# Causal attention scores moved from full-array matmuls to 64 x 64 quarters of TensorE

**Trace summary.** One profiled execution on the slowest core, in us unless ns is written; L12 is line 12 of the kernel. 1 busy time (PEld: TensorE's weight loads), 2 busy tenths in 40 slices (PEclk: granted clock), 3 DMA queues, 4 the chain that ended last, 5 costly groups with the idle time before them and its releaser, 6 DMA issues.

```text
span 769.9 us, 12947 instructions
## 1 busy us (share of the span) xinstructions
PE 561.3 (73%) x3944; PEld 362.7 (47%) x3979; DVE 445.5 (58%) x1149; ACT 311.8 (40%) x495; POOL 254.5 (33%) x257
## 2 busy tenths in 40 slices
PE   0766125576567557999999999997746499969993
PEld 0433124243333223666666666664635256636562
DVE  5676888899687558667667667641854112212221
ACT  1655002643335431455555555564212134424441
POOL 1343950463247652000000000000227767742322
PEclk9898558788978778899999999999955799979998
DMA  7000600000014651143343443203102222221110
GB/s 193 0 0 1 255 5 1 0 1 1 0 42 91 130 170 61 19 64 48 60 62 47 58 63 46 42 3 114 52 17 63 66 83 82 65 62 47 57 45 7
DMA packets 55463, 42.79 MB, mean 56 GB/s; under 512 B 6384, under 2 KB 52851, under 8 KB 54657
## 3 DMA queue, kind: packets, MB, share of 16 engines
q1 hardware_dynamic: 49568, 34.39, 20.2%
q0 software_dynamic: 3264, 6.32, 2.3%
q10 hardware_dynamic: 2592, 1.61, 0.7%
HBM read 24.44 MB, written 17.99 MB: 55 GB/s over the span
## 4 chain that ended last, share of the span: by engine, by line
PE 43%; issue 17%; DVE 14%; POOL 13%; ACT 7%; SPq 2%; DMA 2%; DVEq 1%; POOLq 0%; ACTq 0%
PE ps L1311 8%; PE ps L1215 6%; PE ps L1201 5%; PE ps L1327 4%; ACT mix L701 3%; PE ps L1181 3%; POOL XR L514 3%; POOL sorted_in L537 3%; POOL sorted_res L537 2%; PE ps L1225 2%; DVE xs L819 2%; PE ps L1107 2%; PE ps L1178 2%; POOL rv L496 2%; SPq L392 2%
## 5 line engine op out<-in xcount | busy, mean ns | idle before, releaser
L960 DVE TENSOR_REDUCE M<-ps 128x2 f32<-128x512 f32 (+1 forms) x192 | 129.4, 686 | 49.0 <-PE ps L1173 25.2
L701 ACT ACTIVATE mix<-ps 128x1024 f32<-128x1024 f32 x96 | 97.5, 1024 | 81.9 <-PE ps L1201 81.5
L1063 DVE TENSOR_TENSOR gv<-tr,ps 128x512 f32<-128x512 f32 x38 | 26.1, 687 | 115.8 <-ACT tr L737 115.8
L1311 PE MATMUL ps<-stack_q,stack_k 128*128 x152 | 80.4, 654 | 10.4 <-ACT stack_k L731 10.3
L1094 PE MATMUL ps<-ident,xs 128*128 128x128 f32 x128 | 24.6, 326 | 81.8 <-DVE xs L819 76.6
L527 POOL COPY Vx<-V 128x128 f32 (+1 forms) x32 | 8.4, 294 | 210.7 <-PE ps L1215 210.7
L1201 PE MATMUL ps<-stack_q,stack_k 128*128 128x128 bf16 (+1 forms) x512 | 70.4, 246 | 1.2 <-issue 0.3
L1215 PE MATMUL ps<-mix,Vx 128*32 128x128 f32 (+1 forms) x1024 | 61.5, 335 | 7.4 <-ACT mix L701 6.7
L1142 PE MATMUL ps<-ga,W_qk 128*128 128x512 f32 x64 | 44.4, 856 | 26.2 <-DVE mix L930 22.1
L1094 PEld LDWEIGHTS ps<-ident,xs 128*128 128x128 f32 x128 | 17.3, 167 | 91.8 <-issue 90.7
L566 POOL DMA_INDIRECT out<-stack_k x38 | 37.5, 987 | 67.0 <-DVE stack_k L1072 61.9
(11 more groups left out here) (157 smaller groups left out, 1199.4 us busy)
## 6 DMA issues: line engine op xcount, KB each, us to landing
qk_parts<-Y SPq DMA_DIRECT2D x16, 384.0 KB, 3.0
stack_q<-qk_parts SPq DMA_DIRECT2D x96, 64.0 KB
stack_k<-qk_parts SPq DMA_DIRECT2D x96, 64.0 KB
sorted_res<-stack_q SPq DMA_DIRECT2D x2, 1225.5 KB, 9.2
stack_k<-sorted_res SPq DMA_DIRECT2D x38, 64.5 KB, 1.9
sorted_in<-stack_q SPq DMA_DIRECT2D x2, 1216.0 KB, 6.8
stack_k<-sorted_in SPq DMA_DIRECT2D x38, 64.0 KB, 2.1
X<-in_x SPq DMA_DIRECT2D x8, 256.0 KB, 7.6
```

The lines of the kernel that those rows point to most:

```text
L701: nc.scalar.activation(Pt[:, g % 2, :].rearrange("p (k n) -> p k n", k=2), ps[:, 2 + 2 * (g % 2):4 + 2 * (g % 2), :], ACT.Exp, scale=SCALE ...
L960: dve.tensor_reduce(to, src, AX_X, ALU.max).then_inc(s_max.sem, 1)
L1311: ins = pe.matmul(ps[:, 1 + 2 * n + u % 2, :], hT[:, u % 2, :], W_up[:, ds(e * 2 + n * FF, FF)], start=True, stop=True)
```

**Starting point.**

| | us |
|---|---|
| kernel, median of 3 runs | 771.46 (764.68 to 775.28) |
| span of the profiled execution (12947 instructions) | 769.9 |
| TensorE matmuls busy | 561.3 (73%) |
| VectorE busy | 445.5 (58%) |
| ScalarE busy | 311.8 (40%) |
| GpSimd busy | 254.5 (33%) |

**Computes.**

```python
qkv = h @ attn_w                       # h: layernorm and a causal convolution over three tokens
q, k, v = jnp.split(qkv, 3, axis=-1)   # each reshaped to B, T, n_head=16, D=8
q = q * cos + _rotate_half(q) * sin
k = k * cos + _rotate_half(k) * sin
scores = jnp.einsum('bqhd,bkhd->bhqk', q, k) / jnp.sqrt(jnp.float32(D))
scores = jnp.where(causal, scores, jnp.float32(-1e+30))
p = jax.nn.softmax(scores, axis=-1)
y = jnp.einsum('bhqk,bkhd->bqhd', p, v).reshape(B, T, C)
return y @ proj_w
```

**Patch.** Nothing of what is computed changes. The 16 heads are dealt to two halves of the rows: partitions 0 to 63 hold the stacks of eight heads, partitions 64 to 127 those of the other eight. A score matmul contracts over 48 rows (50 in the turned scores) and writes 64 partitions, so it sits on one quarter of the array. Queries are cut in blocks of 64, and only key blocks up to the diagonal are computed, so a plain tile has 64, 128, 192 or 256 columns per head. A step has 12 plain and 12 turned tiles of one PSUM bank each. In every position the plain tile lies in one row half and the turned tile in the other: the mask matmuls of the plain tile come first, then those of the turned one, then all score matmuls of the plain tile (alternating between the two column halves), then those of the turned tile. Plain and turned scores have three PSUM banks each in place of two and four, and the exponential takes one bank of 512 columns at a time, into six slots. The parts are stored to DRAM in the six combinations that a stack needs, which doubles the bytes, in 12 DMAs of 512 byte rows per chunk where there were 2; a stack is then loaded in 4 DMAs with rows of 4 KB where there were 12 with rows of 512 bytes. The rows of the maxima take 8 small DMAs where there were 2. The weights of the experts get buffers of their own. The loops over the sequences, hardware loops before on the engines, are written out in full. Value heads, projection rows and rotation tables are permuted to match.

```diff
+HG = H // 2
+QB = 64
+NQB = T // QB
+COMBOS = ((0, 3), (3, 2), (5, 1))
+ROWS = 48
+MAX_ROW = 48
...
-GROUPS = ((0, 0, 4), (0, 4, 4), (1, 0, 8), (0, 8, 4), (0, 12, 4), (1, 8, 8))
-NG = len(GROUPS)
-NS = 12
+S_TILES = tuple((i, t, r) for i, n in ((3, 2), (2, 2), (1, 1), (0, 1)) for t in range(n) for r in range(2))
+ST_TILES = tuple((kb, t, r) for kb, t in ((0, 0), (0, 1), (1, 0), (0, 2), (0, 3), (1, 1)) for r in (1, 0))
+NS = len(S_TILES)
+NT_ = len(ST_TILES)
+NG = NT_ // 2
+S_BANKS, ST_BANKS, P_SLOTS = 3, 3, 6
+ONES_2 = 1.0019378662109375
+def nth(sig, m):
+    return 2 * sig.per + m + 1
...
-    qk_dram = nc.dram_tensor("qk_parts", [2, 3, P, TOK], BF16, kind="Internal").ap()
+    qk_dram = nc.dram_tensor("qk_parts", [2, B, 6, P, T], BF16, kind="Internal").ap()
...
-        masks = sb("masks", [P, 2, P])
-        masks_b = sb("masks_b", [P, 2, 4, P], BF16)
+        masks = sb("masks", [P, 3 * QB])
+        masks_b = sb("masks_b", [P, 4, 3 * QB], BF16)
...
-        stack_q = sb("stack_q", [P, LANES * H * T // 2])
-        QS = stack_q[:].bitcast(BF16).rearrange("p (l h t) -> p l h t", l=LANES, h=H)
-        W_up = stack_q[:, 0:E * 2 * FF]
-        W_down = stack_q[:, E * 2 * FF:E * 3 * FF]
-        stack_k = sb("stack_k", [P, LANES * H * T // 2])
-        KS = stack_k[:].bitcast(BF16).rearrange("p (l h t) -> p l h t", l=LANES, h=H)
+        stack_q = sb("stack_q", [P, LANES * HG * T // 2])
+        QS = stack_q[:].bitcast(BF16).rearrange("p (l h t) -> p l h t", l=LANES, h=HG)
+        stack_k = sb("stack_k", [P, LANES * HG * T // 2])
+        KS = stack_k[:].bitcast(BF16).rearrange("p (l h t) -> p l h t", l=LANES, h=HG)
+        W_up_t = sb("W_up", [P, E * 2 * FF])
+        W_up = W_up_t[:]
+        W_down_t = sb("W_down", [P, E * FF])
+        W_down = W_down_t[:]
         Vx = sb("Vx", [P, 2, 2, H, 32])
-        Pt = mix[:].rearrange("p u n t -> p (u n t)")[:, 0:2048].rearrange("p (u n) -> p u n", u=2)
-        M = sb("M", [P, 2, 2, H])
-        mp = hp[:].rearrange("p u s t -> p (u s t)").bitcast(BF16)[0:H, 0:LANES * 2 * T].rearrange(
-            "h (l r t) -> h l r t", l=LANES, r=2)
+        Pt = mix[:].rearrange("p u n t -> p (u n) t")
+        M = sb("M", [P, 2, 2 * NQB * 4])
+        mp = sb("mp", [2 * NQB * 4, LANES, 2, P], BF16)
...
-                    sp.dma_start(qk_dram[n, :, :, ds(c * CH, CH)].rearrange("a p t -> p a t"),
-                                 kq[:, u, n, :, :]).then_inc(s_st.sems[u], 16)
+                    for q in range(SPC):
+                        for x, (k0, m) in enumerate(COMBOS):
+                            part = kq[:, u, n, x:x + 1, q * T:(q + 1) * T].to_broadcast([P, m, T]) if n == 0 \
+                                else kq[:, u, n, 0:m, q * T:(q + 1) * T]
+                            sp.dma_start(qk_dram[n, c * SPC + q, k0:k0 + m].rearrange("a p t -> p a t"), part)\
+                              .then_inc(s_st.sems[u], 16)
...
-                for n, (dst, split) in enumerate(((QS, Q_PART), (KS, K_PART))):
-                    for k, part in enumerate(split):
+                for n, dst in enumerate((QS, KS)):
+                    for r in range(2):
                         sp.dma_start(
-                            dst[D * k:D * (k + 1), u, :, :],
-                            qk_dram[n, part, :, ds(b * T, T)].rearrange("(h d) t -> d h t", d=D),
+                            dst[QB * r:QB * r + ROWS, u, :, :].rearrange("p h t -> p (h t)"),
+                            qk_dram[n, b].rearrange("k p t -> (k p) t").rearrange("(k r h) t -> k r (h t)", r=2, h=HG)[:, r, :],
                         ).then_inc(s_ldst.sems[u], 16)
...
+                    for x in range(2):
+                        row = QB * r + MAX_ROW + x
+                        for c in range(2):
+                            sp.dma_start(
+                                QS[row:row + 1, u, 4 * c:4 * c + 4, :].rearrange("o s t -> o (s t)"),
+                                mp[16 * r:16 * r + 16, u, x, QB * c:QB * c + QB]).then_inc(s_mrow.sems[u], 16)
...
+            for s in range(2, B + 2):
+                if LANES <= s < B:
+                    load_stack(s, s % LANES, s // LANES)
+                max_rows(s - 2, (s - 2) % LANES, (s - 2) // LANES)
...
+            def attend(b):
+                for n in range(NT_):
+                    act.wait_ge(s_ST.sem, s_ST.done(b, n + 1))
+                    m = b * NT_ + n
+                    if n % 2 == 0 and m >= P_SLOTS:
+                        act.wait_ge(s_pv.sem, nth(s_pv, (m - P_SLOTS) // 2))
+                    nc.scalar.activation(Pt[:, m % P_SLOTS, :], ps[:, S_BANKS + m % ST_BANKS, :], ACT.Exp,
                                          scale=SCALE).then_inc(s_exp.sem, 1)
-                    if g in (3, 5):
-                        half = 0 if g == 3 else 1
+                    if n in (7, 11):
+                        half = 0 if n == 7 else 1
                         act.wait_ge(s_pv.sem, s_pv.done(b, 3 * half + 3))
                         act.wait_ge(s_yT.sem, s_yT.done(b, half - 1))
                         nc.scalar.copy(yr[:, half, :], ps[:, 6, :]).then_inc(s_yr.sem, 1)
-            run_steps(act, B, attend, 2)
+            for b in range(B):
+                attend(b)
...
+                i, t, r = S_TILES[n]
+                heads = 2 if i >= 2 else 4
                 dve.wait_ge(s_S.sem, s_S.done(b, n + 1))
                 if n == 0:
                     dve.wait_ge(s_mT.sem, s_mT.freed(b))
-                if n < 4:
-                    to, src = M[:, u, 0, 4 * n:4 * n + 4], ps[:, n % 2, :].rearrange("p (h k) -> p h k", h=4)
-                else:
-                    h = 2 * (n - 4)
-                    to, src = M[:, u, 1, h:h + 2], ps[:, n % 2, :].rearrange("p (h k) -> p h k", h=2)
+                w = (i + 1) * QB
+                to = M[:, u, 16 * r:16 * r + 16].rearrange("p (s i) -> p s i", i=NQB)[:, 2 * t:2 * t + heads, i]
+                src = ps[:, (b * NS + n) % S_BANKS, 0:heads * w].rearrange("p (h k) -> p h k", h=heads)
                 dve.tensor_reduce(to, src, AX_X, ALU.max).then_inc(s_max.sem, 1)
...
+            def score_tiles(b, b2, n):
+                plain, turned = b < B, 0 <= b2 < B
+                if plain:
+                    i, t, r = S_TILES[n]
+                    lane, m = b % LANES, b * NS + n
+                    heads, w = (2 if i >= 2 else 4), (i + 1) * QB
+                    at = QB * r
+                    rows = slice(at, at + ROWS)
+                    bank = ps[:, m % S_BANKS, :]
+                    if m >= S_BANKS:
+                        pe.wait_ge(s_max.sem, nth(s_max, m - S_BANKS))
+                    for c in range(2):
+                        o = bank[QB * c:QB * c + QB, 0:heads * w].rearrange("p (h k) -> p h k", h=heads)
+                        pe.matmul(o[:, :, w - QB:w], ident_b[at:at + QB, at:at + QB], masks_b[at:at + QB, 0:heads, 0:QB],
+                                  start=True, stop=False, skip_group_check=True)
+                if turned:
+                    kb, t2, r2 = ST_TILES[n]
+                    lane2, m2 = b2 % LANES, b2 * NT_ + n
+                    heads2, w2 = (4, P) if kb else (2, T)
+                    at2 = QB * r2
+                    rows2 = slice(at2, at2 + MAX_ROW + 2)
+                    bank2 = ps[:, S_BANKS + m2 % ST_BANKS, :]
+                    if m2 >= ST_BANKS:
+                        pe.wait_ge(s_exp.sem, nth(s_exp, m2 - ST_BANKS))
+                    for c in range(2):
+                        o = bank2[QB * c:QB * c + QB, :].rearrange("p (h k) -> p h k", h=heads2)
+                        pe.matmul(o[:, :, 0:QB * (c + 1)], ident_b[at2:at2 + QB, at2:at2 + QB],
+                                  masks_b[at2:at2 + QB, 0:heads2, QB * (2 - c):3 * QB],
+                                  start=True, stop=False, skip_group_check=True)
+                if plain:
+                    for k in range(heads):
+                        for c in range(2):
+                            g = 4 * c + 2 * t + k
+                            ins = pe.matmul(bank[QB * c:QB * c + QB, k * w:(k + 1) * w],
+                                            QS[rows, lane, g, i * QB:(i + 1) * QB], KS[rows, lane, g, 0:w],
+                                            start=False, stop=True, skip_group_check=True)
+                    ins.then_inc(s_S.sem, 1)
+                if turned:
+                    for k in range(heads2):
+                        for c in range(2):
+                            g = heads2 * t2 + k
+                            k0 = kb * P + c * QB
+                            ins = pe.matmul(bank2[QB * c:QB * c + QB, k * w2 + c * QB:(k + 1) * w2],
+                                            KS[rows2, lane2, g, k0:k0 + QB], QS[rows2, lane2, g, k0:T],
+                                            start=False, stop=True, skip_group_check=True)
+                    ins.then_inc(s_ST.sem, 1)
+            def weigh(b, g):
+                kb, t, _ = ST_TILES[2 * g]
```

(146 more changed lines are left out.)

24 lines of the change are left out of this document (1 added, 23 removed).

**Estimate beforehand.** The prediction took TensorE in the attention stage as the bound: sixteen sequences saving 3.0 us each, 48 us, against 6 us more in stage D, so 771 - 48 + 6 is 729 us, 8 in 10 between 700 and 768.

**Effect.** Faster: a run takes 10.7% less time than it did.

The changed kernel takes 687.57 us (median of 4 runs, 686.78 to 695.36) where the kernel before takes 770.5 us: a ratio of 0.893, 95% interval 0.887 to 0.900, or 83 us less.

A forecast was written before the change was run, and what follows sets the result against it.

The forecast's parts named there:

- What bounds the stage: Attention stage: TensorE sets the pace, busy 19.40 of 20 us at full clock, and still does at 11.4 us a sequence.
- The overlap of the row halves: Attention scores on TensorE: row halves overlap only at tile boundaries, perhaps 0.3 us; scores 6.3 us a sequence, 2.5 less.
- The table load: ScalarE's hardware loop in the attention reloads its table, 1.28 us per two sequences; unrolling saves about 0.5 us a sequence.
- The rest of the step: Attention outside the scores: 5.1 us a sequence, left by a pace of 11.4 us with 6.3 us of scores.
- Stage D: Stores in stage D double in bytes, in shorter rows, with DMA share already 0.61: a cost of 6 us.
- The fills: GpSimd's first fills of buffers, ahead of the first store of stage D: not counted in the prediction.
- The way to the other side: Attention scores: quarters do not overlap, 13.2 us a sequence, kernel about 840 us; slower by over 2% given 0.09.

**Why the forecast had the direction right and the size too small.**

The kernel became 83 us faster, where 42 us were forecast (729 us, range 700 to 768). The main cause of the measured outcome is the attention stage: its pace fell from 14.43 to 10.26 us a sequence, and the stage from 245.7 to 185.3 us, 60 of the 83 us. Almost all of the faster pace is in the scores, which took 9.25 us a sequence before and take 5.13 now. Another 21 us came from the stages ahead of the attention, where the forecast had put a loss of 6.

Three steps of the forecast failed, with about the same weight. Of the roughly 42 us between forecast and measurement, 12 lie in the attention (60 gained, 48 forecast), 15 in stage D (9 gained, a loss of 6 forecast), 12 ahead of the first store (forecast as nothing), and 2 behind the attention.

**What bounds the stage: right.** TensorE set the pace before and is still the fullest engine after, 9.79 of 10.26 us, at a full clock.

**The overlap of the row halves was mis-sized: scores forecast at 6.3 us a sequence, measured 5.1.** The forecast counted columns at 0.43 ns with the two column halves side by side, and let the two row halves overlap only where one tile ends, 0.3 us, because TensorE was thought to take its queue in order. That step failed. The trace shows turned matmuls at 345.84 us while plain ones that precede them in the program start as late as 346.00. With the plain and the turned tile put in the same row half, and nothing else changed, a sequence took 11.09 us in place of 10.26, its scores 6.06 us in place of 5.13, and the kernel 710.6 us in place of 687.6 (the total from two runs 10 us apart, with a lower clock at the start of the attention; the pace is the clean measure). With the matmuls of the two tiles issued in turns the kernel kept its 10.26 us a sequence and took 690 us.

So at least 0.8 of the 4.2 us gained per sequence are the overlap of row halves; at least, because even with both tiles in one half the matmuls of the next position, in the other half, started early. The larger part, from 9.25 to 6.06 us of scores, has no experiment of its own. It goes with fewer columns, 20480 in a row before and 15360 on each column half after, since the key blocks above the diagonal are no longer computed. By an estimate from the price before (9.25 us for 20480 columns, 0.45 ns each) these 5120 columns are 2.3 us. The column halves must overlap for that, and they do: their 30720 columns took 6.06 us, 0.20 ns each. What gave the other 0.9 us was not told apart; the new division of the PSUM banks and the loops of TensorE and VectorE written out were not tried alone.

**The table load was over-sized: forecast 0.5 us a sequence, measured 0.18.** The kernel before with only ScalarE's loop written out lost six of seven table loads of 1.28 us, but gained 0.18 us a sequence; its total was 0.4% lower, with an interval that reaches no change. A load on the chain of waits was taken at nearly its full length (0.64 us a sequence); most of it fell into time that was free.

**The rest of the step: right by luck.** Outside the scores the changed kernel spends 10.26 - 5.13, 5.1 us a sequence on value products, transposes and waits, and the forecast of 11.4 with 6.3 of scores left 5.1 too. But the forecast came to it from 5.6 us before (14.4 less 8.8 of scores) by taking off 0.5 for the table load. In the trace the scores before take 9.06 and 9.45 us in turns, 9.25 in the mean, and leave 5.2 us: the rest hardly fell. Scores that were 0.45 us too short before made up for a table load that was priced too high.

**Stage D: wrong sign.** A cost of 6 us was forecast because the stored bytes double. The stage became 9 us shorter, 57.7 in place of 66.7 us. Loads and stores share one DMA queue. Before, the loads of the first stacks in rows of 512 bytes held it 14.5 us between two stores, and ScalarE waited 16.7 us in the stage for buffers to be stored; with rows of 4 KB the loads hold it 3.7 us, and ScalarE waits 7.0. Over all seven kernels that were profiled the stage is 50 to 53 us plus that wait (57.7 and 7.0, 62.1 and 12.2, 66.7 and 16.7, 70.6 and 20.7 among them; 66.7 and 70.6 come from kernels that are alike in this stage, so single profiles of it can differ by 4 us). With the first loads alone put back into rows of 512 bytes (16 DMAs for two sequences, where the kernel before had 24) the wait grew from 7.0 to 12.2 us and the stage to 62.1, about half of the way back; the other half was not tried. The doubled stores do seem to cost something, later: from the first copy of values to the second the changed kernel takes 26.7 us, 6.2 more than two of its sequences, where the kernel before took 31.0, 2.1 more than two, and TensorE waits 4.1 us there for a row of maxima behind the stores on the queue. The lower clock of this stretch (0.61 against 0.86) can have a part in it. That was read from the traces and not tried by itself.

**The fills were overlooked: 12 us, put at nothing.** The diff halved the stacks and wrote the ones two to a float32 value, so GpSimd's fills shrank from about 30 to 13 us. They look like idle time of GpSimd, but VectorE stood behind them: 10.47 us (a group of four operations) and 10.46 us (one) before, 7.21 us (a group of four) after. With the fills made as long as before, and nothing else, VectorE stood for 7.22, 6.70 and 6.92 us, and stage D began at 225.8 us, as in the kernel before (227.0) and not as in the changed one (214.6). The Trainium skill, "SBUF — State Buffer", section "SBUF: two separate sides", calls the port that the two engines share "an exclusive lock, not a bandwidth split"; the operations that end with the fill, at 106.7 us, agree. A TENSOR_TENSOR beside the same fill did not wait (0.19 us), so not every operation of VectorE meets it.

**The way to the other side** (quarters that do not overlap, 13.2 us of scores, 840 us) is refuted by the 5.1 us.

The stages behind the attention, which the experiments left alone, take 228 to 234 us, and the time goes with the granted clock: 228.1 and 228.3 us at 0.86, 233.7 us at 0.83, with TensorE busy 168.7, 168.3 and 175.1 us. So the 2 us gained there are no more than kernels with equal code in these stages differ by, and up to 5 us in a comparison of two totals can be of this kind. Why the clock differs stays open.

**What to carry to other kernels.**

Tiles of TensorE in different row halves overlapped here far beyond neighbouring instructions, so give two independent streams of small matmuls different halves. The order in which they were issued was worth 0.1 us of scores a sequence, and nothing in the pace. When a diff shrinks buffers, follow every fill and every DMA that the buffers had: here a quarter of the gain lies in the stages ahead of the attention. It came from shorter fills that VectorE stood behind and, as far as it was tried, from loads that no longer held up stores. Price what lies on a chain of waits by taking it away alone: 0.64 us a sequence of table loads were worth 0.18. Compare variants by the pace of the stage that they change: totals also carry the clock of stages that nobody touched.

**What the runs showed of the hardware.**

- Matmuls on the other row half start out of program order: turned ones at 345.84 us, plain ones that come earlier in the program at 345.89 and 346.00.
- A fill's time goes by elements per partition, not by partitions or bytes: ones on 2 partitions by 16384 bfloat16 elements took 13.75 us, zeros on 128 partitions by 8192 float32 elements 6.95 us, ones on 32 partitions by 4096 float32 elements 3.55 us.
- A small VectorE operation (TENSOR_SCALAR) of 0.17 us took 10.46 us when it met such a fill, while a TENSOR_TENSOR beside the same fill took 0.19 us.
